# Attention scores in row halves for the first ten steps, and the ternary FFN weights prepared earlier

**Trace summary.** How to read it: one execution, slowest core, us unless ns; L and a number is a source line. 1 busy time by engine, 2 the same in 40 slices (tenths; PEclk the granted TensorE clock), 3 DMA queues, 4 the chain that set the end, 5 groups by cost and what they waited for, 6 DMA issues and landing times.

```text
span 601.3 us, 10876 instructions
## 1 busy us (share of the span) xinstructions
PE 540.7 (90%) x3537; PEld 413.1 (69%) x3566; DVE 446.7 (74%) x1055; ACT 304.2 (51%) x908; POOL 272.8 (45%) x359
## 2 busy tenths in 40 slices
PE   1899899969999998677998899999999998999996
PEld 1677678547878865355776787878787777875554
DVE  4899997895764547789878965998569787457764
ACT  2711313503333425356896776667884775435552
POOL 3768882265555507377447743684235232000000
PEclk9999998979999999788999999999999999999999
DMA  7992101917777652011001100114000000000011
GB/s 235 351 309 62 36 19 45 249 45 211 207 196 224 134 141 71 0 35 36 2 11 37 27 0 2 37 36 141 1 1 2 1 1 2 2 1 18 28 36 61
DMA packets 40206, 45.85 MB, mean 76 GB/s; under 512 B 11470, under 2 KB 33304, under 8 KB 40152
## 3 DMA queue, kind: packets, MB, share of 16 engines
q1 hardware_dynamic: 29176, 28.11, 15.4%
q0 software_dynamic: 3792, 10.36, 7.2%
q10 hardware_dynamic: 7184, 6.69, 3.3%
HBM read 32.67 MB, written 12.48 MB: 75 GB/s over the span
## 4 chain that ended last, share of the span: by engine, by line
PE 68%; DVE 14%; ACT 5%; issue 4%; DMA 4%; POOL 3%; DVEq 0%; POOLq 0%; ACTq 0%
PE PS L898 8%; PE PS L795 7%; PE PS L869 7%; PE PS L652 6%; PE PS L974 5%; PE PS L889 4%; PE PS L878 3%; PE PS L811 3%; PE PS L856 3%; PE PS L988 3%; PE PS L854 3%; DMA AR<-YG,slotB 2%; PE PS L671 2%; DVE AR L1377 2%; ACT WE L576 2%
## 5 line engine op out<-in xcount | busy, mean ns | idle before, releaser
L576 ACT ACTIVATE WE<-PS,R 128x128 f32<-128x128 f32 x256 | 90.1, 378 | 69.8 <-DVE R L1573 69.8
L1197 POOL TENSOR_TENSOR WE<-WE 64x512 f32<-64x512 f32 x32 | 50.0, 1561 | 107.3 <-PE PS L869 81.0
L869 PE MATMUL PS<-AR,WE 128*128 128x128 f32 x512 | 69.4, 280 | 5.7 <-ACT WE L576 2.0
L869 PEld LDWEIGHTS PS<-AR,WE 128*128 128x128 f32 x512 | 69.6, 197 | 3.6 <-issue 1.3
L652 PE MATMUL PS<-AR 128*128 128x336 f32 (+1 forms) x192 | 52.7, 427 | 17.5 <-DMA AR<-Z 12.9
L1161 POOL DMA_INDIRECT XN<-Xn,tok x47 | 44.8, 953 | 36.9 <-PE PS L780 31.3
L652 PEld LDWEIGHTS PS<-AR 128*128 128x128 f32 x192 | 36.9, 199 | 29.4 <-issue 20.1
L576 ACT ACTIVATION_READ_ACCUMULATOR WE<-PS,R 128x1 f32 x256 | 55.4, 217 | 0.0
L1112 POOL TENSOR_TENSOR AR<-CT 128x224 f32<-128x224 f32 (+6 forms) x105 | 47.4, 490 | 12.2 <-PE PS L652 12.2
L795 PE MATMUL PS<-WE,XN 128*128 x188 | 50.1, 389 | 2.3 <-issue 1.0
L440 ACT ACTIVATE XN<-X,shift,rstd 128x256 f32<-128x256 f32 x31 | 17.2, 594 | 57.1 <-POOL shift L1100 57.1
(11 more groups left out here) (205 smaller groups left out, 1216.1 us busy)
## 6 DMA issues: line engine op xcount, KB each, us to landing
YG<-XN ACTq DMA_DIRECT2D x47, 128.0 KB, 3.4
X<-in_x SPq DMA_DIRECT2D x4, 512.0 KB, 6.1
AR<-Z SPq DMA_DIRECT2D x4, 512.0 KB, 9.2
WE<-in_Wd SPq DMA_DIRECT2D x1, 2048.0 KB, 13.6
Xn<-XN SPq DMA_DIRECT2D x16, 128.0 KB, 1.7
AR<-in_Wo SPq DMA_DIRECT2D x1, 2048.0 KB, 10.1
Xm<-X SPq DMA_DIRECT2D x32, 64.0 KB
X<-Xm SPq DMA_DIRECT2D x8, 256.0 KB, 3.8
```

What stands on the lines that cost most here:

```text
L576: ins = nc.scalar.activation(P[:, u % 2, i, :], bank(a)[:, b * 128:(b + 1) * 128], ACT.Exp, bias=nm[:, u % 2, i:i + 1], accum_out=rs[:, u ...
L869: ins = mm(bank(a)[:, b * 128:(b + 1) * 128], Q[:, u % 2, a, b * 128:(b + 1) * 128], keys[:, 4 * g + b, :], start=False, stop=(b == 3))
L1197: tt(Q[64:128, u % 2, 0, :], ra[64:128, u % 2, :], rbm[64:128, u % 2, :], ALU.add).then_inc(s.q_r, 1)
```

**Starting point.**

- median of three runs: 602.74 us (602.7 to 604.72)
- profiled execution: time, span: 603.08 us, 601.3 us
- TensorE busy: 540.7 us, 90%
- VectorE busy: 446.7 us, 74%
- ScalarE busy: 304.2 us, 51%
- GpSimd busy: 272.8 us, 45%
- chain that ended last: PE 68%, DVE 14%, ACT 5%, issue 4%, DMA 4%, POOL 3%

**Task.**

```python
kv_c = kv @ W_kvc                       # kv: 16 x 128 x 256, KVC = 64
q_c = q @ W_dq                          # QC = 96
q_nope = (q_c @ W_uq)                   # H = 16 heads, HD = 128
q_rope = _rope(q_c @ W_qr)              # R = 64
k_rope = _rope(kv_c @ W_kr)             # one for all heads
scores = (q_nope . k_nope + q_rope . k_rope) * scale      # k_nope = kv_c @ W_uk
scores = where(good, scores, NEG)       # good: seg_id - 8 <= k <= seg_id
out = softmax(scores) @ v @ W_o         # v = kv_c @ W_uv

def ternary_quant(w):
    s = mean(abs(w))
    return clip(round(w / s), -1, 1) * s
h1, h3 = x @ ternary_quant(w1).T, x @ ternary_quant(w3).T  # HIDDEN = 682
x + tanh(g) * (silu(h1) * h3) @ ternary_quant(w2).T
```

**Change tried.** In steps 0 to 9 both heads' queries lie in other places: the tile's part 0 holds the latent queries of both heads (head a in rows 64a to 64a + 63), one ScalarE copy of 128 rows, and part 1 the rope queries of both heads, one GpSimd sum of 128 rows. For that a second arrangement of the rope weights, WRS, is loaded. The scores of a head and batch are then two products over 64 rows, added up in its bank, and the products of the two heads alternate between rows 0 to 63 and rows 64 to 127. Part 0 needs only the copy, and part 1 the sum. Both banks get their mask first and end together. From step 10 on all is as before. The ternary FFN's weights are loaded once the first four batches are combined (w2 after a memset in step 2), their absolute sums are taken in steps 8 to 10, the scales in step 12, and the ternary values in steps 13 to 15 and 20 to 22; the scratch of that work lies in another tile.

```diff
@@ -21,11 +21,15 @@
 NEG = -1e30
 LOOKBACK = 8
 FFN_ROWS = (26, 27)
-FFN_SCALE = 24
+FFN_ABS = 8
+FFN_SCALE = 11
+TERNARY = (13, 14, 15, 20, 21, 22)
 DVE_SUM = 256
 EARLY = 10
 UP_BANKS = ((0, 1), (3, 4))
 DOWN_BANKS = ((2, 5), (0, 1), (3, 4), (6, 7))
+HALVES = 10
+SUMS_DVE = ()
 PARTNER = [(i + 16) % 32 for i in range(32)]
 SCALE = 1.0 / (HD + R) ** 0.5
 
@@ -77,7 +81,7 @@
         gt = sb("gt", [128, 4])
         tg = sb("tg", [128, 4])
         WN = sb("WN", [QC, H // 2, 2, KVC])
-        WRA = WE[0:QC, 9216:10240].rearrange("p (m a c) -> p m a c", m=H // 2, a=2)
+        WRA, WRS = (WE[0:QC, lo:lo + 1024].rearrange("p (m a c) -> p m a c", m=H // 2, a=2) for lo in (9216, 10240))
         R2 = sb("R2", [128, 1536])
         CW = sb("CW", [128, H // 2, D])
         Wk2 = sb("Wk2", [128, DK, 2, KVC])
@@ -176,7 +180,7 @@
         x3n = XNf[:, 3072:4096].rearrange("p (b d) -> p b d", b=4)
         xp = [[XNf[:, 1024 * i + 512 * j:1024 * i + 512 * (j + 1)].bitcast(f16).rearrange("p (k n) -> p k n", k=DK)
                for j in range(2)] for i in range(2)]
-        wtmp = RT[:, 0:1536]
+        wtmp = WE[:, 10240:11776]
         rs = R2[:, 0:16].rearrange("p (u i) -> p u i", u=2)
         nm = R2[:, 16:32].rearrange("p (u i) -> p u i", u=2)
         ri = R2[:, 48:64].rearrange("p (u i) -> p u i", u=2)
@@ -342,6 +347,14 @@
         ctx_in = [s.ctx0, s.ctx1, s.ctx2, s.ctx3]
         x_in = [s.x0, s.x1, s.x2, s.x3]
         yg_out = [s.yg0, s.yg1, s.yg2, s.yg3]
+
+        def rope_sums(u, a):
+
+            on_dve = u in SUMS_DVE
+            earlier = [v for v in range(u) if (v in SUMS_DVE) == on_dve]
+            count = sum(1 if v < HALVES else 2 for v in earlier)
+            return (s.q_rd if on_dve else s.q_r), count + (1 if u < HALVES else a + 1)
+
         block = ctx.enter_context(nc.Block())
 
         @block.sync
@@ -417,9 +430,12 @@
                 sp.dma_start(X[:, 2 * c:2 * c + 2, :], Xm[2 * c:2 * c + 2].rearrange("b s d -> s b d")).then_inc(s.xin, 16)
 
             sp.wait_ge(s.y_blk, NB)
+            for a in range(2):
+                sp.dma_start(WRS[:, :, a, :], Wqr[:, :, 1 - a, :]).then_inc(s.qr_w, 16)
             sp.dma_start(WRA, Wqr).then_inc(s.qr_w, 16)
 
-            sp.wait_ge(s.res2, B)
+            sp.wait_ge(s.cw_ready, 4)
+            sp.wait_ge(s.res2, B // 4)
             sp.dma_start(w1f, w1T.rearrange("(k p) n -> p k n", p=128)).then_inc(s.w_ffn, 16)
             sp.dma_start(w3f, w3T.rearrange("(k p) n -> p k n", p=128)).then_inc(s.w_ffn, 16)
             sp.wait_ge(s.w_abs, 1)
@@ -530,6 +546,9 @@
                 act.wait_ge(s.proj_n, u + 1)
                 if u >= 2:
                     act.wait_ge(s.s_ready, 2 * u - 2)
+                if u < HALVES:
+                    nc.scalar.activation(Q[:, u % 2, 0, :], bank(2), ACT.Copy).then_inc(s.q_n, 1)
+                    return
                 nc.scalar.activation(Q[0:64, u % 2, 0, :], bank(2)[0:64, :], ACT.Copy)
                 nc.scalar.activation(Q[64:128, u % 2, 1, :], bank(2)[64:128, :], ACT.Copy).then_inc(s.q_n, 1)
 
@@ -593,8 +612,8 @@
                     latent(g + 1, (2, 4, 5).index(m))
                 if u in FFN_ROWS:
                     split_rows(0, FFN_ROWS.index(u))
-                if 21 <= u < 24:
-                    i, w = u - 21, (w1f, w3f, w2f)[u - 21]
+                if FFN_ABS <= u < FFN_ABS + 3:
+                    i, w = u - FFN_ABS, (w1f, w3f, w2f)[u - FFN_ABS]
                     act.wait_ge(s.w_ffn, 64)
                     w = w.rearrange("p k n -> p (k n)")
                     nc.scalar.activation(wtmp[:, 0:w.shape[1]], w, ACT.Abs, accum_out=small[:, 32 + i:33 + i]).then_inc(s.abs_sum, 1)
@@ -853,15 +872,36 @@
                     pe.wait_ge(s.q_n, u)
                     mm(bank(2), WN[:, m, :, :].rearrange("p a c -> p (a c)"), qc[g % 2], start=True, stop=True).then_inc(s.proj_n, 1)
                     pe.wait_ge(s.rope_read, u)
-                mm(bank(3), WRA[:, m, :, :].rearrange("p a c -> p (a c)"), qc[g % 2], start=True, stop=True).then_inc(s.proj, 1)
+                mm(bank(3), (WRS if u < HALVES else WRA)[:, m, :, :].rearrange("p a c -> p (a c)"), qc[g % 2], start=True, stop=True).then_inc(s.proj, 1)
                 if u == 0:
                     mm(bank(2), WN[:, m, :, :].rearrange("p a c -> p (a c)"), qc[g % 2], start=True, stop=True).then_inc(s.proj_n, 1)
 
+            def scores_in_halves(u):
+                g = u // 8
+                for a in range(2):
+                    if u >= 1:
+                        pe.wait_ge(s.exp_done, 2 * u - 1 + a)
+                    mm(bank(a), identb, maskb[:, 4 * g:4 * g + 4, :].rearrange("p b k -> p (b k)"), start=True, stop=False)
+                pe.wait_ge(s.q_n, u + 1)
+                for part in range(2):
+                    if part == 1:
+                        pe.wait_ge(*rope_sums(u, 0))
+                    for b in range(4):
+                        for a in range(2):
+                            lo = 64 * a
+                            ins = mm(bank(a)[:, b * 128:(b + 1) * 128], Q[lo:lo + 64, u % 2, part, b * 128:(b + 1) * 128],
+                                     (K01, K10)[a ^ part][lo:lo + 64, 4 * g + b, :], start=False, stop=(part == 1 and b == 3))
+                            if part == 1 and b == 3:
+                                ins.then_inc(s.s_ready, 1)
+
             def scores(u):
                 g = u // 8
+                if u < HALVES:
+                    scores_in_halves(u)
+                    return
                 pe.wait_ge(s.q_n, u + 1)
                 for a, keys in enumerate((K01, K10)):
-                    pe.wait_ge(s.q_r, 2 * u + a + 1)
+                    pe.wait_ge(*rope_sums(u, a))
                     if u >= 1:
                         pe.wait_ge(s.exp_done, 2 * u - 1 + a)
                     mm(bank(a), identb, maskb[:, 4 * g:4 * g + 4, :].rearrange("p b k -> p (b k)"), start=True, stop=False)
@@ -993,7 +1033,7 @@
             pe.wait_ge(s.kt_sb, 2)
             for c in range(3):
                 latent(0, c)
-            pe.wait_ge(s.qr_w, 16)
+            pe.wait_ge(s.qr_w, 3 * 16)
             project(0)
             project(1)
             pe.wait_ge(s.mask, 4)
@@ -1177,6 +1217,23 @@
             for b in range(4):
                 rsqrt(b, 1, s.ln3_stats, b + 1, s.rstd3)
 
+            def rope_sum(u):
+
+                pool.wait_ge(s.rope_mul, u + 1)
+                if 1 <= u < 25 and (u - 1) % 8 < 4:
+                    b = 4 * ((u - 1) // 8 + 1) + (u - 1) % 8
+                    pool.wait_ge(gat[b % 4], 32 * (b // 4 + 1))
+                if u >= 2:
+                    pool.wait_ge(s.s_ready, 2 * u)
+                if u < HALVES:
+                    tt(Q[:, u % 2, 1, :], ra[:, u % 2, :], rbm[:, u % 2, :], ALU.add).then_inc(s.q_r, 1)
+                    pool.wait_ge(*rope_sums(u, 0))
+                    return
+                tt(Q[64:128, u % 2, 0, :], ra[64:128, u % 2, :], rbm[64:128, u % 2, :], ALU.add).then_inc(s.q_r, 1)
+                pool.wait_ge(*rope_sums(u, 0))
+                tt(Q[0:64, u % 2, 1, :], ra[0:64, u % 2, :], rbm[0:64, u % 2, :], ALU.add).then_inc(s.q_r, 1)
+                pool.wait_ge(*rope_sums(u, 1))
+
             for u in range(32):
                 v = u - 2
                 if 0 <= v < 24 and v % 8 < 4:
@@ -1186,18 +1243,8 @@
                 if v in (17, 25):
                     rsqrt(v // 8 * 4 - 8, 4, s.d_stats, v // 8 - 1, s.rstd4)
                     pool.wait_ge(s.rstd4, v // 8 - 1)
-                pool.wait_ge(s.rope_mul, u + 1)
-
-
-                if 1 <= u < 25 and (u - 1) % 8 < 4:
-                    b = 4 * ((u - 1) // 8 + 1) + (u - 1) % 8
-                    pool.wait_ge(gat[b % 4], 32 * (b // 4 + 1))
-                if u >= 2:
-                    pool.wait_ge(s.s_ready, 2 * u)
-                tt(Q[64:128, u % 2, 0, :], ra[64:128, u % 2, :], rbm[64:128, u % 2, :], ALU.add).then_inc(s.q_r, 1)
-                pool.wait_ge(s.q_r, 2 * u + 1)
-                tt(Q[0:64, u % 2, 1, :], ra[0:64, u % 2, :], rbm[0:64, u % 2, :], ALU.add).then_inc(s.q_r, 1)
-                pool.wait_ge(s.q_r, 2 * u + 2)
+                if u not in SUMS_DVE:
+                    rope_sum(u)
                 if 0 <= v + 2 < 24 and (v + 2) % 8 < 4:
                     gather(4 * ((v + 2) // 8 + 1) + (v + 2) % 8)
             rsqrt(8, 4, s.d_stats, 3, s.rstd4)
@@ -1458,7 +1505,7 @@
             def rope(u):
                 dve.wait_ge(s.proj, u + 1)
                 if u >= 2:
-                    dve.wait_ge(s.q_r, 2 * u - 2)
+                    dve.wait_ge(*rope_sums(u - 2, 1))
                 for dst, w in ((rbm, sinT), (ra, cosT)):
                     ins = tt(dst[:, u % 2, :].rearrange("p (b s) -> p b s", b=4), bank(3).rearrange("p (b s) -> p b s", b=4),
                              w.unsqueeze(1).to_broadcast([128, 4, 128]), ALU.mult)
@@ -1482,6 +1529,8 @@
                 dve.wait_ge(s.scale_r, 1)
```

(19 more changed lines are left out.)

**Forecast.** TensorE was taken to bound the attention steps, waiting only where a slower helper is late. 602.7 - 3.5 + 1.5 - 2 + 1.5 = 600.2 us, taken as 599.8 us, range 595.5 to 604.5.

**After the run.** New time over old: 0.9876, so faster.

The changed kernel took 595.89 us (median of four runs, 594.99 to 599.82) against 603.73 us for the kernel before (four runs, 602.7 to 605.52). The ratio is 0.9876, with a 95% interval of 0.9838 to 0.9913, so 5.3 to 9.8 us were gained. Each ratio in this document is formed from the single runs of both kernels and is not the quotient of the two medians. The profiled execution's span fell from 601.3 to 593.0 us; it is the fastest of the four, so sizes read from its trace lean to the large side.

A forecast was written before the change was run, and what follows sets the result against it.

The forecast's parts named there:

- the half scores relieve steps 1 to 3 by about 2 us: Steps 1 to 3: one GpSimd sum replaces two of 1.56 us and a ScalarE copy goes, relieving VectorE's combines; about 2 us gained.
- a relief that might reach further: VectorE's relief might extend further than counted, so 599.8 us was taken instead of the summed 600.2 us.
- TensorE's own work stays level, as the half products overlap: Scores on TensorE: pairs of half products on different rows should overlap, adding no time; otherwise 2.16 us doubles in ten steps.
- both banks end together and wait for all eight exponentials, 1.5 us over steps 3 to 9: Steps 3 to 9: a loop of about 6.2 us against TensorE's 6 us, costing about 1.5 us.
- moving the ternary passes gives back 3.5 of the 4.9 us: Between 455 and 505 us: VectorE passes moved to steps 13 to 15 and 20 to 22 recover 3.5 of TensorE's 4.9 us idle.
- the moved work costs 1.5 us (absolute sums, scales in step 12, earlier loads): Sums lengthening ScalarE's steps 8 to 10 and scales in step 12 cost about 1 us; loads during first gathers about 0.5 us.

**Why the prediction was right, and where it was not.**

The forecast was 599.8 us with a range of 595.5 to 604.5, and faster as the likeliest outcome. The measured 595.89 us lies inside by 0.4 us, at the fast end. The gain was 7.8 us where 2.9 us was forecast, so the direction was foreseen, but the number was held by the width of the range: one term was three times too small.

**The main cause.** The change is faster mainly because GpSimd does one rope sum per step instead of two in the steps that also gather rows. Before, two sums (1.3 to 1.5 us each), two gather issues and the wait for the rows to land made a round of 7.1 to 7.4 us, longer than TensorE's 5.9 us of work in a step; with one sum the round was 5.9 to 6.0 us, below the 6.3 us that TensorE's work then took. The number that shows it: with everything of the change kept and one sum of constants over 64 rows (1.3 us), which nothing reads, put on GpSimd before the gathers, the kernel took 604.87 us, 1.0011 of the kernel before, instead of 595.89 us, 0.9876 of it. Putting the two sums back in place of the one gave 1.0009. The moved FFN work is the smaller part: the kernel with it alone took 600.79 us, a gain of 2.4 us by its ratio of 0.996.

**Step "the half scores relieve steps 1 to 3 by about 2 us": failed, by its size and its reach.** The mechanism named, VectorE's combines held by GpSimd, was there: over the eight combines of the first twelve steps the two instructions of a combine took 16.5 us before and 11.4 us after. But it left out that the gathers, and with them the whole round of GpSimd, come 1.3 to 1.5 us earlier in each step. It took TensorE's early waits to be only those for the rope sum, 3.9 us, all early. Of these 1.0 us stood in step 10, and TensorE waited another 3.20 us at the end of step 2 and 1.15 us in step 10 ahead of the transposes of the gathered rows. It also took both sums of a step to be 1.56 us; the second was 1.35 us. Steps 0 to 3 gave 3.7 us, and steps 10 and 11 another 2.7 us that the forecast did not have at all, since it looked only at the first group of gathers; steps 8 and 9 form half scores too, and steps 8 to 11 gather again. With half scores in steps 0 to 3 only, just 0.8 us of that second gain was left. Against 2 us forecast, with 0.4 us more for a relief that might reach further, stand 6.4 us.

**TensorE's clock, which the prediction had at nothing.** The longer early waits came with a lower granted clock. Between 260 and 290 us the kernel before spent 6.8 us at half speed and the changed kernel 3.4 us; with the extra sum on GpSimd it was 10.2 us, the stretch from 280 to 285 us wholly at 0.50, behind 3.17 us of idle time. That is about half of the 5.9 us which the extra sum cost in steps 0 to 3; the other half is idle time. So part of what the shorter round gave is clock, and it depends on where the low stretch falls: with the half scores alone steps 0 to 3 gave 5.3 us, with the moved FFN work beside them 3.7 us.

The Trainium skill, page "SBUF — State Buffer", section "SBUF: two separate sides", says that an instruction of VectorE with two SBUF inputs and a GpSimd instruction that reads SBUF need the same port pair: whichever starts first holds it by an exclusive lock for its whole length, and the other waits. The trace agrees: a combine instruction took 0.48 us alone and also when it started 0.1 us ahead of a sum, and 1.37 us when it started behind the sum, ending about 0.3 us after it.

**Step "TensorE's own work stays level, as the half products overlap": nearly right.** They overlap: sixteen took 2.06 us when they alternated between the two halves of the rows and 2.82 us when four in a row lay on the same half. The Trainium skill, page "TensorE: Matmul & The Clock Gate", section "Part 3: Packing small matmuls — row/col tiling", says that products in different row groups run at the same time; the trace agrees, as a pair started every 0.22 us, like two records of one full product. But the scores as a whole cost 2.53 us instead of 2.22 us, by gaps of about 0.1 us where full products and half products follow each other, so TensorE has 0.3 us more to do per step.

**Step "both banks end together and wait for all eight exponentials, 1.5 us over steps 3 to 9": right in size, wrong in cause.** 1.9 us were lost from step 4 to step 9, but TensorE shows no idle time there; it is the 0.3 us of its own per step. With full products in steps 4 to 9 the loss was gone. The wait for the exponentials is real only in steps 1 and 2, 3.5 us of idle time, where the forecast had put nothing.

**Step "moving the ternary passes gives back 3.5 of the 4.9 us": right.** From step 27 on the lead grew by 3.6 us, and TensorE's idle time over 50 us fell from 4.9 to 1.7 us; with the FFN work at its old place the lead shrank there instead.

**Step "the moved work costs 1.5 us (absolute sums, scales in step 12, earlier loads)": 2.0 us, by the scales and what follows.** Steps 12 to 26 lost 2.0 us; with the FFN work at its old place they lost nothing, and with it moved alone they lost 2.0 us again. The forecast held that the moved passes fit because VectorE was busy only 11.8 of 20 us. What the forecast missed is the order of the queue at the scales, which an average hides. All engines of the changed kernel in order of time, the end of step 12 and step 13:

```profile
348.71 0.16 DVE L1534 TENSOR_SCALAR small<-small 128x3 f32<-128x3 f32 x1
...
348.91 1.11 DVE L1535 TENSOR_SCALAR small<-small 128x3 f32<-128x3 f32 x1
...
350.44 0.91 DVE L1540 TENSOR_TENSOR small<-small 128x1 f32<-128x1 f32 x1
...
351.58 0.21 DVE L1542 TENSOR_SCALAR small<-small,tg 128x1 f32<-128x1 f32 x1
351.83 1.29 DVE L1622 TENSOR_REDUCE R<-PS 128x4 f32<-128x512 f32 x2
...
358.64 1.12 PE L873 MATMUL PS<-XN,WN 96*128 96x512 f32 x2 [0.60 <-ACT XN L542]
```

Seven small instructions on up to three numbers take 3.1 us (348.71 to 351.79) because each waits for the one before and two last about 1 us; these two end 0.02 to 0.03 us after a sum of GpSimd, which ran beside each (348.70 to 349.99 and 350.07 to 351.33). They stand ahead of the row maxima of step 13. The exponentials start later, behind them ScalarE copies the next group's queries late (357.99 us), and TensorE waits 0.6 us at the first projection that needs them. How the remaining loss splits over the later steps was not taken apart. That the waits link up in this way is read from one trace; no run moved the scales elsewhere.

**What is not of the change.** 1.8 us of the 8.3 us between the two profiles stood already ahead of the attention, in code that both share but for two small loads.

**What to carry to other kernels.**

When an engine off the critical path issues the gathers, add up its whole round (its arithmetic, the issues, the landing that it waits for) and compare it with the step: its busy share, 45% here, doesn't show that it paces the steps that gather. A sum on 128 rows cost GpSimd as much as one on 64 (1.26 us), so a layout that turns two into one shortens each such round by the length of one, until TensorE's own work is the longer, and a price on the busiest engine (0.3 us a step here) is worth paying only in the steps that have the round. Where work is moved into a stretch because an engine has room on average, look at what stands right behind it in that engine's queue.

**What the runs showed of the hardware.**

- A 64-row and a 128-row sum of 512 float32 columns take the same time on GpSimd: both 1.26 us undisturbed.
- Half products over 64 rows that alternate between the row halves overlap in pairs: a pair starts every 0.22 us, as full products do, with about 0.1 us lost at each change between full and half products. With four in a row on the same half sixteen take 2.82 us instead of 2.06 us.
- A VectorE combine instruction that takes 0.48 us alone took 1.37 us behind a started GpSimd sum.
- TensorE's granted clock was 0.50 for 3.4 to 10.2 us between 260 and 290 us of the trace, and sixteen half products that took 2.06 us at 1.00 took 3.67 us there. In the kernel before and in the one with the extra sum, a fall began within 3.2 us of idle time.
- The kernels of this study differ by up to 5.5 us in when the attention starts, with the same code ahead of it but for two loads of weights. A comparison by stages has to subtract that.
